# Attention value projections moved inside the steps, and denominators spread by rounded products

**Profile.** How to read it: one execution, slowest core, us unless ns; L and a number is a source line. 1 busy time by engine, 2 the same in 40 slices (tenths; PEclk the granted TensorE clock), 3 DMA queues, 4 the chain that set the end, 5 groups by cost and what they waited for, 6 DMA issues and landing times.

```text
span 760.1 us, 9895 instructions
## 1 busy us (share of the span) xinstructions
PE 660.9 (87%) x3944; PEld 422.4 (56%) x3944; DVE 486.3 (64%) x649; ACT 313.7 (41%) x459; POOL 216.0 (28%) x247
## 2 busy tenths in 40 slices
PE   4898897688977999999889999798977889799986
PEld 2344445466745666666547774344455567667754
DVE  3528879965676776767515356359699765766752
ACT  2231231233416775657544543220421335486651
POOL 1133845331002231221023243216744220121100
PEclk9899998889979999999979999999989799999999
DMA  9600000000010000000000013000000000000000
GB/s 340 273 1 0 1 0 1 1 1 1 1 63 2 2 3 3 2 1 2 2 1 1 1 56 125 1 0 1 0 1 0 1 1 1 0 4 3 16 17 28
DMA packets 4693, 18.18 MB, mean 24 GB/s; under 512 B 1188, under 2 KB 2726, under 8 KB 3496
## 3 DMA queue, kind: packets, MB, share of 16 engines
q1 hardware_dynamic: 4648, 17.55, 6.2%
HBM read 16.24 MB, written 1.05 MB: 23 GB/s over the span
## 4 chain that ended last, share of the span: by engine, by line
PE 62%; DVE 28%; ACT 5%; issue 3%; DMA 1%; SPq 0%; POOL 0%; DVEq 0%
PE PS L613 6%; PE PS L468 5%; PE PS L844 5%; PE PS L469 5%; DVE mx L1275 4%; DVE PS L1081 4%; PE PS L858 4%; PE PS L800 3%; PE PS L825 3%; PE PS L530 3%; PE PS L724 2%; PE PS L715 2%; PE PS L877 2%; PE PS L734 2%; DVE xm L1051 2%
## 5 line engine op out<-in xcount | busy, mean ns | idle before, releaser
L1275 DVE TENSOR_REDUCE mx<-PS 128x2 f32<-128x1024 f32 (+1 forms) x96 | 117.2, 1221 | 49.1 <-PE PS L800 35.5
L1565 ACT ACTIVATE probs<-PS 128x1024 f32<-128x1024 f32 x96 | 98.0, 1021 | 59.8 <-PE PS L825 59.6
L1777 POOL CAST mxs<-mx 128x8 fp32r<-128x8 f32 x32 | 6.1, 191 | 202.9 <-DVE mx L1275 202.9
L844 PE MATMUL PS<-probs,vp 128*32 128x256 f32 x768 | 52.9, 395 | 0.0
L587 PE MATMUL PS<-vhi,sel 128*128 128x512 f32 x64 | 38.6, 602 | 16.5 <-DVE xc L1096 4.9
L1707 POOL TENSOR_TENSOR xm<-xm,xaP 128x1024 f32<-128x1024 f32 x20 | 44.3, 2229 | 23.7 <-DVE xm L1051 23.7
L825 PE MATMUL PS<-qst,kst 64*128 64x256 f32 x384 | 41.0, 291 | 9.9 <-ACT probs L1565 8.8
L1081 DVE TENSOR_TENSOR PS<-PS,kS 128x512 f32<-128x512 f32 x64 | 43.6, 687 | 9.4 <-PE PS L590 9.3
L825 PEld LDWEIGHTS PS<-qst,kst 64*128 64x128 f32 x384 | 33.9, 189 | 17.7 <-ACT probs L1565 12.7
L1715 POOL TENSOR_TENSOR sq<-sq,rr 128x512 f32<-128x512 f32 x16 | 20.4, 1277 | 81.1 <-DVE sq L1096 81.1
L468 PE MATMUL PS<-xm,wr 128*128 128x512 f32 x72 | 38.7, 620 | 5.3 <-DVE xm L1051 4.4
(11 more groups left out here) (215 smaller groups left out, 1523.9 us busy)
## 6 DMA issues: line engine op xcount, KB each, us to landing
wa<-in_wa SPq DMA_DIRECT2D x1, 3328.0 KB, 23.9
wr<-in_w SPq DMA_DIRECT2D x3, 1024.0 KB, 5.0
xm<-in_sel SPq DMA_DIRECT2D x1, 1536.0 KB, 10.5
wr<-in_w SPq DMA_DIRECT2D x1, 1280.0 KB, 13.2
wa<-in_wa SPq DMA_DIRECT2D x1, 1280.0 KB, 7.3
wr<-in_w SPq DMA_DIRECT2D x1, 1152.0 KB, 5.2
X<-in_x SPq DMA_DIRECT2D x2, 512.0 KB, 5.4
C<-in_ctx SPq DMA_DIRECT2D x1, 1024.0 KB, 16.8
```

The source lines that it names most:

```text
L844: last = mm(PS[32 * h:32 * h + 32, 4, (G % 2) * SEQ:(G % 2 + 1) * SEQ], vp[:, place, block + kt, head * VW:head * VW + 32], probs[:, G % 2 ...
L1275: v.tensor_reduce(out, got, AX_X, ALU.max).then_inc(s.max_ready, 1)
L1565: a(probs[:, G % 2, kk, t].rearrange("p e i q -> p e (i q)"), PS[:, 0:2, :], ACT.Exp)\
```

**Starting point.**

- median of three runs: 762.39 us (759.33 to 762.67)
- profiled execution, its own time: 762.05 us
- its span: 760.1 us
- mean granted TensorE clock: 0.953
- TensorE matmul busy: 660.9 us (87%)
- VectorE busy: 486.3 us (64%)
- ScalarE busy: 313.7 us (41%)
- GpSimd busy: 216.0 us (28%)
- chain that ended last: TensorE 62%, VectorE 28%, ScalarE 5%

**Task.**

```python
# first attention: 16 heads of 16; keys and values come from the context and from x (512 keys)
q = x @ q_w + q_b
k, v = split(concat(ctx, x) @ kv_w + kv_b)
y = x + softmax(q @ k.T / 16 + mask) @ v @ out_w + out_b      # the mask covers the context keys
x = x + gelu(rmsnorm(y) @ mlp_w1 + mlp_b1) @ mlp_w2 + mlp_b2
# second attention: keys and values from the layer-normed context (256 keys)
q, k, v = x @ Wq.T, ln(ctx) @ Wk.T, ln(ctx) @ Wv.T
x = x + tanh(gate) * (softmax(q @ k.T * 16**-0.5 + mask) @ v @ Wo.T)
```

**Change tried.** The values of every batch are projected inside its own steps: in the fourth step of the batch in the first attention, in its first step in the second. Nothing of them is left ahead of the steps, and the orders of TensorE and VectorE at the end of the RWKV block lose the entries that stood for it. The inverted denominators are copied to a rounded high part, the rest is subtracted to a rounded low part, and both are spread by rounded products with a selection matrix that is now held rounded too.

```diff
-PE_END = (... + ["last"] * 7 + ["begin"] * 2 + ["last"] * 2 + ["begin"] + ["last"] * 2 + ["begin"] + ["last"] * 4)
+PE_END = (... + ["last"] * 7 + ["begin"] * 2 + ["last"] * 8)
-DVE_END = (["last"] * 2 + ["first"] * 2 + ["last"] * 11 + ["begin"] + ["last"] * 3 + ["begin"] + ["last"] * 2)
+DVE_END = (["last"] * 2 + ["first"] * 2 + ["last"] * 15 + ["begin"] + ["last"])
@@ pieces of a step, first attention
-                        (3, 0): (late, [("v", b, 0, 0)]), (3, 1): (late, [("v", b, 0, 1)]),
-                        (3, 2): (late, [("v", b, 1, 0)]), (3, 3): (late, [("v", b, 1, 1)])}
+                        (3, 0): (inside, [("v", b, 0, 0)]), (3, 1): (inside, [("v", b, 0, 1)]),
+                        (3, 2): (inside, [("v", b, 1, 0)]), (3, 3): (inside, [("v", b, 1, 1)])}
@@ second attention
-            rows = {0: [(old >= 0, ("sum", old)), (own, ("q", b, 1))],
+            rows = {0: [(old >= 0, ("sum", old)), (inside, ("v", b, 0, 0)), (inside, ("v", b, 0, 1)), (own, ("q", b, 1))],
@@ TensorE, ahead of the steps
-                for b in early_v(at):
-                    for i in range(len(srcs)):
-                        for t in range(2):
-                            project_v(b, i, t)
-                    if b % (at + 1) == at:
-                        yield
@@ TensorE, spread_denominators
-                        emptied("sum", ob)
+                        pe.wait_ge(s.rlow_ready, BATCH * at + ob + 1)
                         bank = use("den", ob, i)
                         for og in (2 * i, 2 * i + 1):
-                            last = mm(PS[:, bank, og % 2 * SEQ:(og % 2 + 1) * SEQ], K("sum_pick", og), rden[:, :],
-                                      start=True, stop=True)
+                            out = PS[:, bank, og % 2 * SEQ:(og % 2 + 1) * SEQ]
+                            mm(out, R("sum_pick", og), rhigh[:, :], start=True, stop=False)
+                            last = mm(out, R("sum_pick", og), rlow[:, :], start=False, stop=True)
@@ VectorE, invert, after the reciprocals
+                        wait_read(dve, at, "sum", ob)
+                        v.tensor_copy(rhigh[:, :], rden[:, :]).then_inc(s.rhigh_ready, 1)
+                        dve.wait_ge(s.rhigh_ready, BATCH * at + ob + 1)
+                        v.tensor_tensor(rlow[:, :], rden[:, :], rhigh[:, :].bitcast(F32), ALU.subtract)\
+                            .then_inc(s.rlow_ready, 1)
@@ VectorE, ahead of the steps
+                yield
                 dve.wait_ge(s.ones_ready, at + 1)
-                for b in early_v(at):
-                    for i in range(KT // 2):
-                        keep_v(b, i)
-                    if b % (at + 1) == at:
-                        yield
@@ VectorE, a step of the second attention
                         maximum(0)
+                        if has(at, k - 1, "v"):
+                            keep_v(b, 0)
                         if k < ATT_STEPS:
                             key_stack(0)
```

More of the change, by code:

```diff
@@ L79 @@
 CSIZES = dict(mean=P, eps=1, y_eps=1, token_pick=BLOCKS * P, head_mean=P, head_sum=P, reduce=2 * 32, ident=P,
-              head_pick=CH * P, any_pick=P, blocks=BLOCKS, sum_pick=GROUPS * P, head_var=CH * 32, sums=32, key_aug=1, query_aug=1)
-RSIZES = dict(spread=S * P, k_high=4 * P, k_low=4 * P, q_high=4 * P, q_low=4 * P)
+              head_pick=CH * P, any_pick=P, blocks=BLOCKS, head_var=CH * 32, sums=32, key_aug=1, query_aug=1)
+RSIZES = dict(spread=S * P, k_high=4 * P, k_low=4 * P, q_high=4 * P, q_low=4 * P, sum_pick=GROUPS * P)
 A1_VECS = dict(q_b=CH, k_b=CH, o_b=CH, norm=CH, b1=MT, b2=CH, v_b=DIM)
@@ L114 @@
 PE_END = (["last"] + ["first"] + ["last"] + ["first"] + ["last"] + ["begin"] + ["last"] * 7 + ["begin"] * 2 +
-    ["last"] * 2 + ["begin"] + ["last"] * 2 + ["begin"] + ["last"] * 4)
-DVE_END = (["last"] * 2 + ["first"] * 2 + ["last"] * 11 + ["begin"] + ["last"] * 3 + ["begin"] + ["last"] * 2)
+    ["last"] * 8)
+DVE_END = (["last"] * 2 + ["first"] * 2 + ["last"] * 15 + ["begin"] + ["last"])
 ACT_END = (["first"] * 12 + ["last"] * 4 + ["begin"] * 2 + ["last"] * 4 + ["begin"] + ["last"] * 4)
@@ L178, in build @@
             rden = sb("rden", [P, SEQ], stack=st)
+            rhigh = sb("rhigh", [P, SEQ], F32R, stack=st)
+            rlow = sb("rlow", [P, SEQ], F32R, stack=st)
             mx = sb("mx", [P, 2, 2, GROUP], stack=st)
@@ L225, in build @@
             x2_ready fr_ready fk_ready rr_ready relu_ready kk_ready fv_ready fmul_ready x_out
-            ring_ready bank5_free bank6_free bank7_free qhi_ready qlo_ready khi_ready klo_ready
+            ring_ready bank5_free bank6_free bank7_free qhi_ready qlo_ready khi_ready klo_ready rhigh_ready rlow_ready
             scores_ready max_ready mhi_ready mlo_ready shift0 shift1
@@ L296, in keys @@
             return HT if at == 0 else SEQ
-        def early_v(at):
-            return range(HB if at == 0 else BATCH)
         def v_place(at, b):
@@ L309, in fill @@
             inside, old = 0 <= k < ATT_STEPS, b - 2
-            more, own, late = inside and b + 1 < BATCH, inside and b > 0, inside and b not in early_v(at)
+            more, own = inside and b + 1 < BATCH, inside and b > 0
             if k == STEPS - 1:
@@ L353, in build @@
             first = [("q", 0, 0), ("q", 0, 1), ("k", 0, 0), ("k", 0, 1)]
-            first += [("v", b, i) for b in early_v(at) for i in range(keys(at) // SEQ)]
             uses, ends = list(first), list(first)
@@ L1874, in constants @@
         put(con, COFF, "token_pick", np.broadcast_to(i[:, None] == 32 * q, (P, P)).astype(f32), q)
-        put(con, COFF, "sum_pick", (i[:, None] == 32 * q + i[None, :] // 32).astype(f32), q)
         con[32 * q:32 * q + 32, COFF["blocks"] + q] = 1
@@ L1891, in constants @@
         put(sel, ROFF, "spread", spread[V_ORDER], j)
+    for q in range(GROUPS):
+        put(sel, ROFF, "sum_pick", (i[:, None] == 32 * q + i[None, :] // 32).astype(f32), q)
     for t in range(4):
```

**Estimate beforehand.** TensorE was taken to set the pace in both attentions, so work moved counts almost one for one: 762.4 - 3.3 - 2.0 + 4.2 + 6.5 - 5.5 + 1.5 + 0.5 = 764.3, say 764.5 us; range 757 to 771 us.

**After the run.** The edit cost 1.5% of the run time.

The changed kernel takes 774.26 us (median of four executions) against 762.25 us before (also four): the ratio is 1.0147, with a 95% interval from 1.012 to 1.0173. It is slower, by about 1.5%. One of its four executions was in a slow state (847.75 us at a mean granted clock of 0.771) and is left out of the ratio.

What follows compares the result with a forecast made beforehand.

Steps and rivals of the forecast that it cites:

- In the second attention the values land in full steps, 6.5 us of 7.4: Second attention's steps: four batches of value projections, 7.4 us of TensorE, were to add 6.5 us there.
- slower alternative, 768.5 us: Attention steps: values cost all 14.8 us, gaps ahead give back only 5.3 us; 768.5 us; chance of slower 0.38.
- Ahead of the second attention 2 us come back: Chain ahead of the second attention's steps: without the value projections it was to end about 2 us earlier.
- First attention: 3.3 us less ahead, 4.2 us more in the steps: First attention: chain ahead ends about 3.3 us earlier; values in light steps 3 and 7 add 4.2 of 7.4 us.
- Cheaper denominators: 5.5 us less on TensorE, 2 us more on VectorE, so 3.5 us less: Denominator spread: rounded products save 5.5 us in seven batches' steps; VectorE's split adds 1.5 us, and 0.5 at the end.
- 0.5 was forecast: Closing chain of the last batch: the split denominators were to cost 0.5 us net.

**Why the prediction was wrong.**

**The main cause.** The changed kernel took 774.26 us against 762.25, ratio 1.0147. It became slower because the values of the second attention left a place where they cost little (without their 7.4 us of products the chain there was about 1.5 us shorter) for steps in which TensorE was already full, and because VectorE empties their bank too late there, behind the first maximum of the next step. With the values of the second attention moved alone the kernel took 774.91 us, ratio 1.0185 to before: as much as with the whole change (ratios 1.0147 and 1.0163 in its two measurements). With their copy put into their own step and nothing else different it took 768.94 us, 6 us less. In the traces the scores of the second attention took 80.0 us before, 90.4 with the values moved and 84.9 with the early copy. So of 10.4 us there 5.5 are the late copy and 4.9 the products; each of the two is about 1.7 us at each of three batch boundaries. That the loss of the whole change was not larger is in part luck with the clock: 3.9 us of what its profile wins elsewhere is a stretch behind the first attention's scores in which the same instructions took 10.79 us instead of 14.66.

**"In the second attention the values land in full steps, 6.5 us of 7.4": the step that failed.** That TensorE was full was read rightly, and the products do cost about their own time. Missed was the wait behind them: the scores of the second attention took 90.4 us instead of 80.0 with the values moved there. Three banks serve all small pieces in turn, and the diff showed the copy of the values behind the first maximum of the next step. The key stack (the products that build the keys for the scores) due in the same bank waited for it, 1.44 us three times (4.3 us), while VectorE had stood idle for 3.3 us, for the last 1.4 of them with the values ready. The forecast counted what the pieces take on TensorE, and not when their bank comes free. Its slower alternative, 768.5 us, left this out too: it let the values cost all of their 14.8 us, and was still some 6 us too low.

**"Ahead of the second attention 2 us come back": the chain gained about 1.5 us, the clock took it.** From the start of the first query projection of the second attention to that of the 32-record projection it went from 22.9 to 21.3 us. But TensorE had just waited 2.30 and 2.67 us where before it computed values, and those records then ran partly at the lower of its two clocks (1.2 instead of 2.4 GHz): 9.30 us instead of 7.17. With eight float32 products that only fill the gaps they took 7.17 us again, and the kernel 772.92 us (ratio 1.0133 to before) instead of 774.91 (1.0185). In the four kernels profiled with empty gaps these records took 9.09 to 9.57 us, in the three with work there, filler or values, 7.17. The values had been filler that also held the clock up. The Trainium skill, in "TensorE: Matmul & The Clock Gate", section "What's actually happening", says that the throttled state is the default and that activity releases it. By that rule removing filler slows what follows, and the trace agrees: granted clock 0.80 from 630 to 640 us, and 1.00 with the gaps filled.

**"First attention: 3.3 us less ahead, 4.2 us more in the steps": near, but without the clock.** With the values of both attentions moved, the chain ahead was about 3.1 us shorter, of which 1.7 us went back to the clock (32 records in 8.86 us instead of 7.17), so 1.4 us were left; the scores were 3.5 us longer (156.5 against 153.0). In the total it is not seen: 774.6 us with both moved, 774.91 us with the second alone. The clock hides a difference of this size in that pair. With the second alone, the unchanged scores of the first attention took 155.3 us, at a granted clock of 0.65 from 240 to 250 us (1.00 before), and the stretch behind them took 13.31 us where it took 10.79 with both moved.

**"Cheaper denominators: 5.5 us less on TensorE, 2 us more on VectorE, so 3.5 us less": near in sum by luck.** With the denominators changed alone the kernel took 756.95 us instead of 761.36, 4.4 us less. In the profiles it is 4.8 us, and 3.9 of them are the stretch named above, 14.66 us before and 10.79 with the new denominators, with no instruction of the denominators in it: its granted clock was 0.61 from 380 to 390 us and 0.88 from 390 to 400 us before, and 1.00 here. No run shows that the change keeps the clock up there. About 0.9 us is left for the denominators. In the first attention's scores they save 1.2 us (151.8 against 153.0). In those of the second they save nothing: the cast (0.29 us) and the subtraction (0.42 us) delay the next maximum, TensorE waits for maxima 4.0 us instead of 1.7, and the scores take 80.8 us instead of 80.0. At the very end they lose 2.1 us where 0.5 was forecast (28.7 us from the last scores instead of 26.6): the wait for the denominators is 0.8 us longer, and behind that wait of 2.68 us the last sixteen output records ran at the lower clock, 5.67 us instead of 3.69. On top of the moved values the denominators gave about 1.2 us (774.6 without them, 773.37 with them).

**What to carry to other kernels.**

Before work is moved from an idle stretch into a loop of fixed order, follow its buffer: which piece uses the bank next, and behind which instruction of the evicting engine the copy stands; here that cost as much as the products. Filler ahead of a burst of products is not free to remove, because it holds TensorE's clock; count what comes back at the lower clock against the wait that is won. And when two parts of a change go together, measure each alone: here the kernel with the denominators alone is faster (ratio 0.9934), the one with the moved values slower (1.0172). Then compare stretches in which both kernels run the same instructions: most of the first figure is one such stretch at a higher clock.

**What the runs showed that was not expected.**

The same wait in the same place is followed by either clock. At the end of the second attention TensorE waits 1.89 us for the inverted denominators in every kernel with float32 products. Before the change, the eight records behind it took 2.00 us and the sixteen of the output 3.69, and so it is in both kernels with values moved and nothing else changed. With the values of the second attention moved and their copy in its own step (first fence), and with the gaps ahead of it filled instead (second), they took longer:

```profile
756.65 3.53 PE L883 MATMUL PS<-rden,con 128*128 128x256 f32 x8 [1.89 <-DVE rden L1239]
759.98 3.85 PE L864 MATMUL PS<-On,wa 128*128 128x256 f32 x16
```

```profile
762.26 3.29 PE L891 MATMUL PS<-rden,con 128*128 128x256 f32 x8 [1.89 <-DVE rden L1247]
765.34 4.05 PE L872 MATMUL PS<-On,wa 128*128 128x256 f32 x16
```

That is 1.5 us of difference between traces of a stretch in which the kernels are the same, so the length of one wait does not decide alone whether the clock falls. The Trainium skill, in "TensorE: Matmul & The Clock Gate", section "What's actually happening", calls the release of the clock at a kernel's start run-variable. Here it is a fall, between kernels and not between runs of one, and no run shows that it has the same reason. A gain or loss of 1 to 2 us behind such a wait should not be put down to a change without a second look.
